# Attention values as 32-column weights of four heads side by side, with the turned exponentials streamed

### What does this kernel compute?

```python
def _L0_attn_ref(w, Wq, Wk, Wv, Wr, u_bias, v_bias):
    ...
    AC = jnp.einsum('bhid,bhjd->bhij', q + u_bias[None, :, None, :], k)
    BD = jnp.einsum('bhid,hjd->bhij', q + v_bias[None, :, None, :], rp)
    BD = _rel_shift(BD)
    attn = jax.nn.softmax((AC + BD) * scale, axis=-1)
    out = jnp.einsum('bhij,bhjd->bhid', attn, v)
    return out.transpose(0, 2, 1, 3).reshape(B, Lq, D)

def _L1_attn_ref(x, W_qkv, W_o):
    ...
    Q, K = (apply_rope(Q), apply_rope(K))
    scores = jnp.einsum('bhqd,bhkd->bhqk', Q, K) / jnp.sqrt(jnp.float32(d_k))
    causal = jnp.tril(jnp.ones((S, S), dtype=bool))
    scores = jnp.where(causal, scores, -jnp.inf)
    attn = jax.nn.softmax(scores, axis=-1)
    out = jnp.einsum('bhqk,bhkd->bhqd', attn, V)
    out = out.transpose(0, 2, 1, 3).reshape(B, S, d_model)
    return jnp.einsum('bsi,oi->bso', out, W_o)
...
    x = x + _L0_attn_ref(_layernorm(x, axis=-1), L0_attn_Wq, L0_attn_Wk, L0_attn_Wv, L0_attn_Wr, L0_attn_u_bias, L0_attn_v_bias)
```

### What was edited?

Instead of a block of exponentials, the values of one head, padded with zeros to 32 columns, are the weights, and the turned exponentials of that head (up to 256 columns) are streamed. Four heads (two pairs) write to the four 32-row groups of a PSUM tile `OT`, so the product is made once every two steps, one step later than before. Each half of a sequence's output is copied from `OT` to `OTs`, turned back with eight transposes through the bank `EX`, and normalized from there in two halves (`turn_back`, `normalize`), spread over the steps of the next sequence. `ET` grows to four heads. The extras of both kinds are merged into one schedule. The first 16 steps and the last 15 are now unrolled around a loop of 16 steps, and steps past pair 127 do nothing.

```diff
--- before.py
+++ after.py
@@ -415,13 +415,14 @@
 
 
 
+
     rel = kind == "rel"
     NH, HD, G, WIN = 16, 8, 8, 384
     NW = 3 if rel else 2
     BF = mybir.dt.bfloat16
     scale = HD ** -0.5
-    BEGIN = 2 if rel else 3
-    blocks = [(0, 0), (0, 1), (1, 0), (1, 1)] if rel else [(0, 0), (1, 0), (1, 1)]
+    BEGIN, TAIL, PAIRS = G, G - 1, NB * G
+    blocks = [(0, 0), (1, 0), (0, 1), (1, 1)] if rel else [(0, 0), (1, 0), (1, 1)]
     keys = (lambda t: L) if rel else (lambda t: P * (t + 1))
     with Phase(nc, tag) as ph:
         xs = ph.sb("xs", [P, L])
@@ -432,14 +433,14 @@
         strips = ph.sb("strips", [P, G, NW, L + 2], BF)
         S, E = ph.sb("S", [P, 2, 2, 2, L]), ph.sb("E", [P, 2, 2, 2, L])
         least = ph.sb("least", [P, 2, 2, 2])
-        ET = ph.sb("ET", [P, 2, len(blocks), P])
-        V = ph.sb("V", [P, 2, 2, NH, HD + 1])
+        ET = ph.sb("ET", [P, 4, len(blocks), P])
+        V = ph.sb("V", [P, 2, 2, NH, 32])
+        OTs = ph.sb("OTs", [P, 4, L])
         rec, O = ph.sb("rec", [P, 2, NH]), ph.sb("O", [P, 2, NH, HD])
         SC = ph.ps("SC", [P, 2, 2, L])
         TU = ph.ps("TU", [P, 4, P])
-        OV = ph.ps("OV", [P, 512])
+        OT = ph.ps("OT", [P, 2, L])
         PJ, EX = ph.ps("PJ", [P, 512]), ph.ps("EX", [P, 512])
-        sums = OV[:, 0:2 * NH * 9].rearrange("p (t h c) -> p t h c", t=2, h=NH)
         if rel:
             ub, vb = ph.sb("ub", [P, 1]), ph.sb("vb", [P, 1])
             wr, emb = ph.sb("wr", [P, P]), ph.sb("emb", [P, 2 * L])
@@ -454,7 +455,7 @@
             cross = ph.sb("cross", [P, 2, 2, L])
             oT = ph.sb("oT", [P, L])
         names = ("loaded cleared prepared staged projected prepped crossed parts_made split spread_qk spread_v strips_qk "
-                 "strips_v x_made x_kept scored shifted exped turned et_copied valued recips normed o_turned o_copied "
+                 "strips_v x_made x_kept scored shifted exped turned et_copied valued ot_kept backed recips normed o_turned o_copied "
                  "final added v_made v_copied rp_made rp_kept rp_split rp_spread rp_ready passed").split()
         sm = {n: ph.sem(n) for n in names}
         written = [[ph.sem(f"written{i}{t}") for t in range(2)] for i in range(2)] if rel else None
@@ -467,14 +468,19 @@
                 eng.wait_ge(sem, value)
 
         def exists(b, j):
-            return not isinstance(b, int) or j >= 0
+            return not isinstance(b, int) or 0 <= 16 * b + j < PAIRS
+
+        def inside(b, n):
+            return not isinstance(b, int) or 0 <= n < NB
 
         def steps(eng, step):
             for j in range(-8, BEGIN):
                 step(0, j)
-            with eng.Fori(0, NB // 2) as b:
+            with eng.Fori(0, NB // 2 - 1) as b:
                 for j in range(BEGIN, BEGIN + 16):
                     step(b, j)
+            for j in range(BEGIN, 16 + TAIL):
+                step(NB // 2 - 1, j)
 
         with nc.Block() as block:
             @block.sync
@@ -519,20 +525,18 @@
                     read(b, j + 3, 0)
 
                 steps(sp, step)
-                END = 16 * (NB // 2 - 1) + BEGIN + 15
-                for t in range(2):
-                    for p in (END + 2, END + 3):
+                for p in range(PAIRS - 4, PAIRS):
+                    for t in range(2):
                         sp.wait_ge(written[p % 2][t], 16 * (p // 2 + 1))
-                for p in range(END - 1, END + 4):
-                    for t in range(2):
-                        if p + t < END + 4 and p + t >= END:
-                            sp.wait_ge(landed[p % 4][t], 16 * (p // 4 + 1))
+                        sp.wait_ge(landed[p % 4][t], 16 * (p // 4 + 1))
 
             @block.gpsimd
             def _(pool):
                 pool.memset(spread[:, :, :, :, :, :, :].rearrange("p w k g r c d -> p (w k g r c d)"), 0.0).then_inc(sm["prepared"], 1)
                 pool.memset(strips[:, :, :, :], 0.0).then_inc(sm["cleared"], 1)
-                pool.memset(V[:, :, :, :, :], 1.0).then_inc(sm["cleared"], 1)
+                pool.memset(V[:, :, :, :, :], 0.0).then_inc(sm["cleared"], 1)
+                pool.wait_ge(sm["cleared"], 2)
+                pool.memset(V[:, :, :, :, HD:HD + 1], 1.0).then_inc(sm["cleared"], 1)
                 pool.wait_ge(sm["prepared"], 1)
                 for w, parts_of in enumerate((PART_OF_Q, PART_OF_K)):
                     for c in range(8):
@@ -581,7 +585,7 @@
                 split(0, 0)
                 stage(1)
                 split(1, 1)
-                with pool.Fori(0, NB // 2) as i:
+                with pool.Fori(0, NB // 2 - 1) as i:
                     for s in range(2):
                         stage(2 * i + s + 2)
                         split(2 * i + s + 2, s)
@@ -590,7 +594,7 @@
             def _(pe):
                 pe.wait_ge(sm["loaded"], loads)
                 pe.wait_ge(sm["prepared"], 2)
-                pe.wait_ge(sm["cleared"], 2)
+                pe.wait_ge(sm["cleared"], 3)
                 if rel:
                     pe.matmul(EX[:, :], wr[:, :], emb[:, :], start=True, stop=True).then_inc(sm["rp_made"], 1)
                     pe.wait_ge(sm["rp_split"], 5)
@@ -660,18 +664,28 @@
                                           start=k == 0, stop=k == 2)
                         o.then_inc(sm["spread_v"], 1)
 
-                def values(b, j, h):
+                def values(b, j):
+
                     if not exists(b, j):
                         return
-                    p, g, n = 16 * b + j, j % G, 2 * b + j // G
-                    if g == 0 and h == 0:
+                    g, n = j % G, 2 * b + j // G
+                    if g in (1, 5):
+                        until(pe, sm["ot_kept"], 2 * n + g // 4)
+                    if g == 1:
                         until(pe, sm["v_copied"], n + 1)
-                        until(pe, sm["normed"], n)
-                    until(pe, sm["et_copied"], 2 * p + h + 1)
-                    for i, (t, c) in enumerate(blocks):
-                        o = pe.matmul(sums[:, t, 2 * g + h, :], ET[:, h, i, :], V[:, j // G % 2, c, 2 * g + h, :],
-                                      start=c == 0, stop=(t, c + 1) not in blocks)
+                    until(pe, sm["et_copied"], 2 * (16 * b + j) + 2)
+                    for c in range(2):
+                        first = 0 if rel or c == 0 else P
+                        for h in range(4):
+                            i = blocks.index((first // P, c))
+                            o = pe.matmul(OT[32 * h:32 * h + 32, g // 2 % 2, first:L], V[:, j // G % 2, c, 2 * g - 2 + h, :],
+                                          ET[:, h, i:i + 2 - first // P, :], start=c == 0, stop=c == 1)
                     o.then_inc(sm["valued"], 1)
+
+                def turn_back(n, t):
+                    for q in range(4):
+                        o = pe.transpose(EX[:, q * P:(q + 1) * P], OTs[:, q, t * P:(t + 1) * P], ident[:, :])
+                    o.then_inc(sm["backed"], 1)
 
                 def project(n, left, right):
                     pe.matmul(EX[:, 0:L], left[:, :], xs[:, :], start=True, stop=True)
@@ -687,58 +701,45 @@
                         o = pe.transpose(EX[:, t * P:(t + 1) * P], O[:, t, :, :], ident[:, :])
                     return o
 
-                def rel_extras(b, j):
+                def extras(b, j, place):
                     g, n = j % G, 2 * b + j // G
-                    if g == 0:
+                    if g == 0 and place == 0 and inside(b, n + 1):
                         until(pe, sm["staged"], n + 2)
                         until(pe, sm["v_copied"], n + 1)
                         project(n + 1, wq, wk).then_inc(sm["projected"], 1)
-                    if g == 1 and exists(b, j - G):
-                        until(pe, sm["prepped"], n + 2)
-                        until(pe, sm["normed"], n)
-                        turn_out(n - 1).then_inc(sm["final"], 1)
-                    if g == 2:
-                        until(pe, sm["prepped"], n + 2)
-                        until(pe, sm["added"], n + 1)
-                        make_values(n + 1)
-
-                def rope_extras(b, j, place):
-                    g, n = j % G, 2 * b + j // G
-                    if g == 0 and place == 0:
-                        until(pe, sm["staged"], n + 2)
-                        until(pe, sm["v_copied"], n + 1)
-                        project(n + 1, wq, wk).then_inc(sm["projected"], 1)
-                    if g == 0 and place == 1:
+                    if g == 0 and place == 1 and inside(b, n + 1) and not rel:
                         until(pe, sm["parts_made"], 2 * n + 3)
                         project(n + 1, wqx, wkx).then_inc(sm["crossed"], 1)
-                    if g == 1 and place == 0 and exists(b, j - G):
-                        until(pe, sm["parts_made"], 2 * n + 4)
-                        until(pe, sm["normed"], n)
-                        turn_out(n - 1).then_inc(sm["o_turned"], 1)
```

(79 more changed lines are left out.)

### What does the profiler show before the change?

How to read it: one execution, slowest core, us unless ns; L and a number is a source line. 1 busy time by engine, 2 the same in 40 slices (tenths; PEclk the granted TensorE clock), 3 DMA queues, 4 the chain that set the end, 5 groups by cost and what they waited for, 6 DMA issues and landing times. The chain is left out here.

```text
span 7047.1 us, 116799 instructions
## 1 busy us (share of the span) xinstructions
PE 5656.3 (80%) x34664; PEld 4122.8 (59%) x34664; DVE 4400.9 (62%) x10907; ACT 3196.3 (45%) x5893; POOL 2054.1 (29%) x1398
## 2 busy tenths in 40 slices
PE   6776999987777988987987996996667756588677
PEld 5664777766665756745776673773443445433564
DVE  6995554548996756744554773774755438454674
ACT  6775555557775544543444553554111240113223
POOL 6994111119993414402111441430011000110120
PEclk8998877879999999987888998997558865599889
DMA  0001666650000000000000000000010000100000
GB/s 26 0 0 56 204 196 191 199 161 0 0 0 10 0 3 10 0 3 6 1 1 10 1 0 13 1 0 9 8 36 13 1 7 6 48 1 3 9 0 16
DMA packets 233293, 220.14 MB, mean 31 GB/s; under 512 B 55108, under 2 KB 227224, under 8 KB 233112
## 3 DMA queue, kind: packets, MB, share of 16 engines
q1 hardware_dynamic: 231064, 214.02, 10.2%
q0 software_dynamic: 2048, 4.20, 0.2%
HBM read 107.27 MB, written 110.89 MB: 31 GB/s over the span
## 5 line engine op out<-in xcount | busy, mean ns | idle before, releaser
L1772 POOL TENSOR_TENSOR l0a_S<-l0a_sim 128x1024 f32<-128x1024 f32 x256 | 494.3, 1968 | 87.4 <-ACT l0a_sim L1835 63.2
L1772 POOL TENSOR_TENSOR l0b_S<-l0b_sim 128x1024 f32<-128x1024 f32 x256 | 494.3, 1969 | 79.8 <-ACT l0b_sim L1835 52.9
L819 DVE CUSTOM_DVE_ANT_0 l0att_S<-l0att_SC,l0att_BD 128x256 f32<-128x256 f32 x520 | 198.6, 419 | 278.5 <-PE l0att_SC L630 255.8
L1807 PE MATMUL l0b_WT<-ident,l0b_w 128*128 128x128 f32 x2048 | 268.3, 287 | 68.4 <-DVE l0b_w L1905 63.6
L1807 PE MATMUL l0a_WT<-ident,l0a_w 128*128 128x128 f32 x2048 | 269.4, 288 | 65.5 <-DVE l0a_w L1905 60.8
L1905 DVE SCALAR_TENSOR_TENSOR l0a_w<-l0a_S,l0a_best,l0a_SG 128x1024 f32<-128x1024 f32 x256 | 311.2, 1276 | 7.5 <-ACT l0a_SG L1852 4.4
L1905 DVE SCALAR_TENSOR_TENSOR l0b_w<-l0b_S,l0b_best,l0b_SG 128x1024 f32<-128x1024 f32 x256 | 311.1, 1276 | 7.1 <-ACT l0b_SG L1852 4.1
L758 ACT ACTIVATE l0att_XS<-l0att_XP 128x768 f32<-128x768 f32 x266 | 214.0, 805 | 217.3 <-PE l0att_XP L617 217.3
L1807 PEld LDWEIGHTS l0b_WT<-ident,l0b_w 128*128 128x128 f32 x2048 | 239.3, 147 | 112.1 <-DVE l0b_w L1905 111.8
L1807 PEld LDWEIGHTS l0a_WT<-ident,l0a_w 128*128 128x128 f32 x2048 | 240.9, 148 | 108.7 <-DVE l0a_w L1905 108.7
L819 DVE CUSTOM_DVE_ANT_0 l1att_S<-l1att_SC,l1att_mask 128x128 f32<-128x128 f32 (+1 forms) x524 | 166.4, 353 | 219.8 <-PE l1att_SC L630 199.5
(11 more groups left out here) (699 smaller groups left out, 15286.4 us busy)
## 6 DMA issues: line engine op xcount, KB each, us to landing
shifted_rows<-l0att_XS SPq DMA_DIRECT2D x266, 384.0 KB, 2.7
l0att_BD<-shifted_rows SPq DMA_DIRECT2D x265, 256.0 KB, 3.0
enter_raw<-L_attn_w SPq DMA_DIRECT2D x4, 512.0 KB, 6.9
token_rows<-l2ar_rows SPq DMA_DIRECT2D x32, 64.0 KB, 1.5
l2ae_wgt<-L_ffn_gate_w SPq DMA_DIRECT2D x32, 64.0 KB, 2.0
l2ae_wut<-L_ffn_up_w SPq DMA_DIRECT2D x32, 64.0 KB, 2.1
l2ae_wdt<-L_ffn_down_w SPq DMA_DIRECT2D x32, 64.0 KB, 2.0
token_rows<-l2br_rows SPq DMA_DIRECT2D x32, 64.0 KB, 1.5
```

Source lines behind the costliest of these rows:

```text
L819: dve.tensor_tensor_reduce(S[:, j % 2, h, t, 0:keys(t)], SC[:, h, t, 0:keys(t)], add, -scale, 3e38, ALU.add, ALU.min, least[:, j % 2, h, t ...
L1772: pool.tensor_tensor(S[:, h, :].rearrange("p (a c) -> p a c", a=NK), a, c, ALU.add).then_inc(sm["summed"], 1)
L1807: o = pe.matmul(WT[:, n // 4, (n % 4) * P:(n % 4 + 1) * P], w[:, h % W_RING, n * P:(n + 1) * P], ident[:, :], start=h == 0 and n % 4 == 0, ...
```

### What were the times without the change?

| | |
|---|---|
| time, median of 3 runs | 7032.8 us (7027.35 to 7037.9) |
| profiled execution, its own time | 7048.85 us |
| its span | 7047.1 us |
| mean granted TensorE clock | 0.844 |
| PE / PEld busy | 5656.3 us (80%) / 4122.8 us (59%) |
| DVE / ACT / POOL busy | 4400.9 (62%) / 3196.3 (45%) / 2054.1 us (29%) |

### Did it help?

The kernel now needs 3.7% less time.

The changed kernel takes 6774.3 us (median of 8 runs, 6769.5 to 6787.0) against 7034.0 us for the kernel before, measured beside it: ratio 0.9633, 95% interval 0.9621 to 0.9645, about 260 us less. The profiled execution spans 6768.1 us, 279.0 less than the one before.

What follows compares the result with a forecast made beforehand. Both stages were taken as bound by TensorE. Savings of 186 and 141 us from shorter pairs, plus 23 us for fewer pairs, less 25 us of drain, gave 325 us: 6,710 us, range 6,590 to 6,880.

Steps and rivals of the forecast that it cites:

- The main cause: Value product in both stages: a quarter as many matmuls, on four column groups of the array; side-by-side running decides the gain.
- The forecast of 0.6 us a pair for the product: New product on TensorE, four abreast: 0.6 us a pair (rotary 0.5), against 2.15 and 1.72 before.
- The relative stage: Relative-distance stage: a pair falls from 6.6 to 5.1 us, saving 186 us over 128 pairs.
- 0.2 for turning back: Turning the output back on TensorE: eight transposes a sequence add about 0.2 us a pair.
- 0.3 of waits: Copies, normalization and waits behind the product and turning back: some 0.3 us a pair.
- The DMA share: DMA queues, busy 0.65 of the relative stage before, would rise to 0.85 and help keep the rest.
- The failed term: Rotary stage: a pair falls from 4.7 to 3.6 us, saving 141 us over 128 pairs.
- The steps past the last pair: End of each stage: two pairs fewer in each save 23 us.
- the drain: Last sequence's output, turned back over seven more steps, costs back about 25 us.
- The way to the other side: Column groups run one after another: 16 records of 0.3 us, 2.4 us a pair, about 7,090 us; slower given 0.06.
- The fear of a lower clock in an emptier stage: TensorE's granted clock, 0.80 and 0.84 before, might fall in the emptier stage, costing part of the gain only.

### Why was the prediction right, and where it was off?

The forecast was 6710 us (6590 to 6880), 325 us less than before; 6774.3 us was measured, some 260 less.

**The main cause holds: four column groups of the array work side by side.** With the four heads of a product sent to one column group instead of four, the same number and shape of matmuls (the sum over the key blocks was left out), the kernel took 7071.8 us, 0.4% more than the kernel before. So the overlap carries 289 us, more than the whole gain of 260. Streaming the exponentials instead of loading them as weights brings nothing on the whole without the overlap: 6.37 us a pair against 6.65 before in the relative stage, but 5.28 against 4.72 in the rotary one. A product of two pairs takes 1.07 us in four groups and 3.64 us in one, 3.4 times as long. The Trainium skill (TensorE: Matmul & The Clock Gate, Measured speedup vs the span model) has 2.38 times for three column tiles and a span that grows by some 4 ns a tile. This trace agrees in kind, with four groups and shorter streams. The forecast of 0.6 us a pair for the product (0.5 in the rotary stage) was met: 73.1 us over 128 pairs, 0.57, and 67.5 us, 0.53.

**The relative stage came out as forecast, for a reason that was half missing.** 5.1 us a pair were forecast and 5.10 measured (6.65 before). The 5.1 can be had from TensorE's busy time before, 6.1 us a pair, less 2.15 for the old product, with 0.6 for the new one, 0.2 for turning back and 0.3 of waits in place of all the idle time before; the text of the forecast didn't write this out. The forecast kept TensorE's clock, and it rose from 0.80 to 0.98. The matmuls other than the product took (793 - 279)/130 = 3.95 us a pair before and (493 - 73)/128 = 3.28 after, although eight transposes a sequence were added. With the product, TensorE was busy 3.85 us a pair instead of the 4.75 of that sum. Against that its idle time grew from 0.5 to 1.2 us a pair, where 0.3 us were given to copies and waits. The two errors, 0.9 us each, cancelled: that the time a pair was met is luck in part. More than half of the idle time stood before the distance rows, 45 us for VectorE's copy of the strips and 41 us for ScalarE's copy of earlier rows, which the forecast didn't name. The DMA share, put at 0.85, was 0.82.

**The failed term is the rotary stage.** From 4.7 us a pair it was to fall to 3.6 (141 us) and fell to 4.26 (59 us for 127 intervals of 0.46). ScalarE copies each half of the output at the end of its step, behind four exponentials, while TensorE wants to turn it back in the middle of the same step: it stood 2.7 us in each of 15 sequences, 40.5 us, and worked at the lower clock behind the pause. The prediction had put copies, normalization and all such waits at 0.3 us a pair, without walking through the order of ScalarE's step; TensorE's idle time was 1.13 us a pair. With that one copy moved to the head of the step the rotary stage took 3.69 us a pair, 72 us less in all, the clock there rose from 0.91 to 0.98, and the kernel took 6701.1 us, 342 less than the kernel before beside it. So the forecast 325 us were there to be had, and the copy's place alone took most of what the rotary stage fell short by. But even then two errors cancel, as in the relative stage: TensorE was busy 2.85 us a pair, with some 3.2 in the forecast's sum, and idle 0.8.

**The steps past the last pair** were put at 23 us gained and 25 us given back for the drain. Alone they brought 36 us (7042.7 to 7007.0). In the traces of the kernels before and after, two steps fewer of 6.65 us and three fewer (not two) of 4.72 make 27.5 us, and behind the last scores the changed kernel has only 4.2 and 1.5 us more than before in the two stages. This error went the other way, 24 us more gain than forecast. With 197 us from the shorter pairs of the relative stage (186 forecast) and 59 from the rotary ones (141 forecast), and 1.8 us at the start, these are the 279.0 us between the traces.

**What the prediction didn't price: the place of the product, one step later and behind the next scores.** With the short product put back to the end of the step, the kernel took 6848.4 us, 63 more than the changed kernel when each is taken against the kernel before. TensorE then waits for VectorE's copy of the turned exponentials (67.0 us in the relative stage, 1.6 in the changed kernel). With the long old product in the new place, in the kernel before without its extra steps, the time rose by some 80 us: the relative stage lost (6.53 to 7.25 us a pair), the rotary one gained (4.80 to 4.59). So the place doesn't carry the gain by itself. It is worth its 63 us with the short product, and what it is worth depends on the product's length and on the stage.

**The way to the other side** was that the groups run in turn, 7090 us. The groups did run side by side. Forced into one group, the kernel took 7071.8 us, near that price, but a record took 0.23 us and not 0.3, so a pair 1.8 us and not 2.4. The fear of a lower clock in an emptier stage was wrong in direction: the clock rose from 0.80 to 0.98 in the relative stage and from 0.84 to 0.91 in the rotary one.

### What carries over to other kernels?

When a matmul streams few columns against a full-width weight load, try it the other way round with narrow weights, but only if several such products can write to different column groups at once; one after another they took 1.8 us a pair here, where the old product took 2.15 and 1.72. A product that consumes another engine's result belongs behind work that doesn't, and its place has to be judged again once its length has changed. For every new hand-over walk through the order of the step on both engines: the place of a copy of 0.58 us behind four exponentials cost 72 us in one stage. A forecast that comes out right for a stage should still be taken apart into busy and idle time: here both were off by 0.9 us a pair.

### What the hardware did that was not expected

The granted clock didn't follow TensorE's busy share in the relative stage. In the kernel before TensorE was busy 793 of 856 us (93%) at a clock of 0.80, so part of the stage ran at 1.2 GHz. After the change it was busy 76% at 0.98; with the product in one column group 82% at 0.97; with most of the old product left out 76% at 0.92; with the old product ahead of the transposes 91% at 0.73. In the kernel before the clock also fell where TensorE had no long pause. From 705.0 to 707.3 us it worked on the old product at a granted clock of 1.00, with no wait longer than 0.32 us, and from 708.3 us the clock was 0.50; the same order, product and then fall, stands one step earlier (698.4 to 700.7 us, then 701.5) and one later (711.6 to 714.0, then 715.1). The Trainium skill (TensorE: Matmul & The Clock Gate, What's actually happening) ties the clock to the array's recent activity; no run here shows how the profile's busy share stands to that, and taken by itself it doesn't order these five. That order alone shows no cause, as every step has the product in it, but the rise to 0.92 with most of it left out and the 0.97 with the longer new product in one column group point to the old product. What in its 128-column weights and nine streamed columns held the clock down was not tested by itself.

In the rotary stage of the changed kernel a pause was followed by the lower clock: behind 2.71 us of waiting six spreading matmuls took 1.47 us instead of 0.82, and without the pause the stage's clock was 0.98 instead of 0.91. The Trainium skill, in the same section, has the clock at 1.2 GHz when the array has idled. This trace agrees in direction, while the three falls in the relative stage before had no such pause ahead of them.
